# Mixture of experts by dispatch: each chosen expert's tokens gathered in memory instead of every expert on every token

## The chip, the cores and the metric

One NeuronCore of a Trainium2 chip. The metric is the device time of one execution in microseconds (us).

## The reference, cut to what matters

A gated cross-attention layer followed by a mixture-of-experts layer, in float32, for 8 sequences of 256 tokens with 128 channels:

```python
x = x + tanh(g_xattn) * attention(layernorm(x), ctx)      # 16 heads of 8, causal self + cross, two softmaxes
h = layernorm(x)                                          # [2048, 128]
probs = softmax(h @ router_w.T)                           # 8 experts
topk_w, sel = top_k(probs, 2)
combine = (one_hot(sel, 8) * topk_w[..., None]).sum(axis=1)
t = einsum('td,eid->tei', h, w1)                          # w1 [8, 512, 128]
y = t[..., 256:] * silu(t[..., :256])
x = x + tanh(g_ffn) * einsum('tei,ehi,te->th', y, w2, combine)   # w2 [8, 128, 256]
```

Six of the eight columns of `combine` are zero for each token.

## The kernel before

Both kernels are written by hand for the five engines, with semaphores: each engine runs its queue in order, and a function such as `pool_clear` is what that engine has queued for one step. PE is the matmul engine, DVE the vector engine, ACT the scalar engine, POOL the general engine; SP issues all DMAs.

**Attention** goes over 8 batches (`batches`, the middle ones in a hardware loop), each in 8 steps s = 0 to 7: four heads per step, self-attention in even steps, cross-attention in odd ones. PE computes scores three steps ahead (LEAD), DVE takes their row maxima (`dve_max`), POOL places them in a matrix (`pool_place_max`), PE turns and subtracts them two steps ahead (TURN), PE computes the shifted scores again, transposed, ACT takes the exponential, POOL clears the upper triangle of the diagonal blocks in even steps (`pool_clear`), and PE weighs the values one step later (`pe_weigh`, which waits for the clears). Scores go to two slots of PSUM in turn (`a_pair`): whatever uses a slot (scores, "project", "values", "out") has its number in a list (`a_names`), and PE may write a slot when the use two before has been read. In between, POOL and SP prepare the next batch's stacks through memory, and two steps of each batch (5 and 6) split one expert's weights into a rounded high part (`act_weights_high`) and a low part (`pool_weights_low`, L1174).

**Experts**: matmuls run on float32r operands, a high and a low part of each, with three products for each result. The tokens go in 4 chunks of 512. For each expert e and each half k of the inner width, `pe_chunk` computes gate and up (6 matmuls of 512 columns, L356), ACT takes silu, DVE multiplies by up (L524) and by the combine weight spread over the partitions by a matmul (L529), ACT and POOL split y (L575, L615), and `pe_down` adds three matmuls of 512 columns (L334) to one accumulator; so all 8 experts are computed for all tokens. The routing of a chunk (`dve_norm_chunk`, `dve_route`: second norm, logits, softmax, rank of each expert by comparison with every other) is done in pieces beside the chunk before it, that of chunk 0 in the last batch (`PREPARE_FIRST`). x is [128 tokens, 16 tiles, 128] in SBUF throughout.

## Time and profile before

| | us |
|---|---|
| three timed runs | 454.42, 458.94, 465.98; median 458.94 |
| the profiled execution | 450.16 |
| its span, first to last instruction | 448.4 |
| PE busy | 412.3 (92%) |
| DVE busy | 316.1 (70%) |
| ACT busy | 260.9 (58%) |
| POOL busy | 240.1 (54%) |
| mean granted clock of TensorE | 0.979 of full |

The rows further down come from the profiled execution, with times from the start of its span. "Busy" leaves out register, semaphore and DMA-issuing instructions; an idle time is given with the engine and line that ended it. A DMA is on the row of the engine that issues it, and its landing is told apart.

### The profile page before, as it was taken

The page shows a single profiled execution, that of the slowest core. Times are in us where ns is not written, and L with a number is a line of the kernel's source. Part 1 is how long each engine was busy: PE and PEld are TensorE (multiplying, and loading weights), DVE is VectorE, ACT ScalarE, POOL GpSimd, SP SyncE. Part 2 cuts the span into 40 slices and gives each one's busy share as a digit, 9 for nine tenths or more (in the row PEclk, how much of TensorE's full clock was granted, in tenths as well). Part 3 has the DMA queues.
Part 4 walks back from the last instruction along what each step waited for, and adds up shares of the span by engine and source line. Part 5 has one row for each costly group of instructions (what it writes and reads, how often), then busy time and mean ns, then how long its engine had stood idle before and what let it go on. Part 6 is the DMA issues. An engine that isn't in the chain of part 4 may idle for free.

```text
span 448.4 us, 11337 instructions
## 1 busy us (share of the span) xinstructions
PE 412.3 (92%) x3376; PEld 276.4 (62%) x3376; DVE 316.1 (70%) x574; ACT 260.9 (58%) x551; POOL 240.1 (54%) x470
## 2 busy tenths in 40 slices
PE   2499989899999999999999887889999999999996
PEld 1256655666666656656665464567677767776774
DVE  7765675775776758767767665597877877695664
ACT  2116768667776787777767664445444554445443
POOL 4704656456556563665555445255655656545552
PEclk9999999999999999999999995899999999999999
DMA  5620613513315125143161000000000000000000
GB/s 145 205 78 2 202 35 99 180 44 123 114 42 197 36 93 181 41 137 97 64 198 49 1 1 1 1 0 1 0 1 25 0 1 23 0 0 1 24 1 24
DMA packets 22432, 27.74 MB, mean 62 GB/s; under 512 B 2944, under 2 KB 16768, under 8 KB 22400
## 3 DMA queue, kind: packets, MB, share of 16 engines
q1 hardware_dynamic: 22400, 27.35, 19.2%
q8 instruction: 16, 0.26, 0.2%
q14 instruction: 16, 0.13, 0.1%
HBM read 17.90 MB, written 9.44 MB: 61 GB/s over the span
## 4 chain that ended last, share of the span: by engine, by line
PE 79%; DVE 5%; ACT 4%; issue 4%; POOL 3%; DMA 2%; SPq 1%; ACTq 0%; POOLq 0%; DVEq 0%
PE psum L356 18%; PE psum L733 12%; PE psum L334 11%; PE psum L670 10%; PE psum L659 4%; PE psum L771 4%; PE psum L711 3%; PE psum L742 3%; PE psum L652 2%; ACT probs L1017 2%; PE psum L653 2%; PE psum L376 2%; PE psum L714 2%; PE psum L777 2%; DVE rowmax L909 2%
## 5 line engine op out<-in xcount | busy, mean ns | idle before, releaser
L1017 ACT ACTIVATE probs<-psum 128x384 f32<-128x384 f32 (+1 forms) x256 | 126.1, 548 | 62.6 <-PE psum L669 35.7
L615 POOL TENSOR_TENSOR y_lo<-y,y_hi 128x512 fp32r<-128x512 f32 x63 | 82.0, 1301 | 68.0 <-ACT y_hi L575 66.6
L909 DVE TENSOR_REDUCE rowmax<-psum 128x6 f32<-128x768 f32 x64 | 61.3, 958 | 50.1 <-PE psum L659 45.5
L912 DVE TENSOR_REDUCE rowmax<-psum 128x4 f32<-128x1024 f32 x64 | 77.2, 1221 | 9.0 <-PE psum L653 6.4
L582 ACT ACTIVATE silu<-psum 128x512 f32<-128x512 f32 x64 | 38.2, 598 | 68.8 <-PE psum L356 68.4
L670 PE MATMUL psum<-qshift,kstack 32*128 32x256 f32 x384 | 70.2, 363 | 3.7 <-ACT full L1034 1.2
L524 DVE TENSOR_TENSOR gated<-silu,psum 128x512 f32<-128x512 f32 x64 | 43.9, 686 | 32.0 <-PE psum L356 29.3
L733 PE MATMUL psum<-probs,vext 128*32 128x256 f32 (+1 forms) x1024 | 65.4, 375 | 0.4 <-POOL probs L1159 0.4
L670 PEld LDWEIGHTS psum<-qshift,kstack 32*128 32x128 f32 x384 | 39.1, 190 | 38.6 <-ACT probs L1017 21.2
L1145 POOL CAST mpad<-rowmax 128x8 fp32r<-128x8 f32 x64 | 12.7, 198 | 89.7 <-DVE rowmax L918 48.6
L1159 POOL TENSOR_SCALAR_AFFINE_SELECT probs<-probs 128x256 f32<-128x256 f32 x128 | 49.2, 407 | 8.8 <-ACT probs L1017 8.6
L356 PE MATMUL psum<-x_hi,w_hi 128*128 128x512 f32 (+1 forms) x128 | 52.1, 407 | 0.0
L356 PE MATMUL psum<-x_hi,w_lo 128*128 128x512 f32 (+1 forms) x128 | 50.7, 396 | 0.0
L356 PE MATMUL psum<-x_lo,w_hi 128*128 128x512 f32 (+1 forms) x128 | 50.2, 392 | 0.0
L529 DVE TENSOR_TENSOR y<-gated,psum 128x512 f32<-128x512 f32 x64 | 44.0, 687 | 4.7 <-DVE gated L524 2.7
L575 ACT CAST y_hi<-y 128x512 fp32r<-128x512 f32 x64 | 39.2, 613 | 10.9 <-DVE y L529 10.6
L733 PEld LDWEIGHTS psum<-probs,vext 128*32 128x32 f32 x1024 | 27.8, 112 | 24.7 <-issue 9.0
L653 PE MATMUL psum<-kstack,qstack 32*128 32x256 f32 x256 | 33.3, 338 | 3.2 <-issue 1.3
L1040 ACT CAST qshift<-psum 128x256 fp32r<-128x256 f32 x64 | 24.3, 379 | 9.4 <-PE psum L714 9.4
L334 PE MATMUL psum<-y_hi,w_hi 128*128 128x512 f32 x64 | 28.5, 445 | 0.0
L356 PEld LDWEIGHTS psum<-x_hi,w_hi 128*128 128x128 f32 x128 | 24.1, 189 | 6.3 <-issue 1.0
L356 PEld LDWEIGHTS psum<-x_hi,w_lo 128*128 128x128 f32 x128 | 24.1, 189 | 5.6
(126 smaller groups left out, 748.6 us busy)
## 6 DMA issues: line engine op xcount, KB each, us to landing
parts<-part SPq DMA_DIRECT2D x32, 256.0 KB, 2.3
qstack<-parts SPq DMA_DIRECT2D x48, 128.0 KB, 2.8
kstack<-parts SPq DMA_DIRECT2D x48, 128.0 KB, 2.8
w_stage<-w12t SPq DMA_DIRECT2D x8, 384.0 KB, 3.4
x_all<-x SPq DMA_DIRECT2D x1, 896.0 KB, 5.8
out<-x_all SPq DMA_DIRECT2D x3, 256.0 KB, 2.5
ctxT<-ctx_in SPq DMA_DIRECT2D x8, 64.0 KB, 2.2
out<-x_all SPq DMA_DIRECT2D x2, 128.0 KB, 1.9
```

The costliest lines, as they stand in the source:

```text
L334: mm = nc.tensor.matmul(bank_out, w[:, e, col:col + C], yy[:, e % 2, k, :], start=e + k + i == 0, stop=e == NE - 1 and k == IT - 1 and i == 2)
L356: mm = nc.tensor.matmul(bank, w[:, e, col:col + P], xx[:, tok], start=i == 0, stop=i == 2)
L524: nc.vector.tensor_tensor(gated[:, k, :], silu[:, k, :], bank_up[k], ALU.mult)\
L529: nc.vector.tensor_tensor(y[:, e % 2, k, :], gated[:, k, :], bank_comb[e % 2], ALU.mult)\
L615: nc.gpsimd.tensor_tensor(y_lo[:, e % 2, k, :], y[:, e % 2, k, :], y_hi[:, e % 2, k, :].bitcast(F32), ALU.subtract).then_inc(y_split, 1)
L653: return nc.tensor.matmul(a[:, T * tile:T * (tile + 1)], q, k, start=True, stop=True)
L670: return nc.tensor.matmul(slot[:, T * tile:T * (tile + 1)], k, q, start=True, stop=True)
L733: mm = nc.tensor.matmul(bank_o[head_rows(j), T * attn + skip:T * (attn + 1)], vext[:, par, attn, key_tile, GH * g + j, :], pr, start=key_t ...
L909: op = nc.vector.tensor_reduce(rowmax[:, s % 4, heads, 0:3], slot[:, :, 0:3 * P].rearrange("p j (c k) -> p j c k", k=P), AX_X, ALU.max)
L912: op = nc.vector.tensor_reduce(rowmax[:, s % 4, heads, 0::3], slot.rearrange("p j (t k) -> p j t k", k=T), AX_X, ALU.max)
L1017: nc.scalar.activation(probs[:, GH * (s % 2) + j, 0:width], b_slot(b, name)[:, 0:width], ACT.Exp, scale=SCALE).then_inc(b_free, 1)
L1159: nc.gpsimd.affine_select(out=diagonal, in_=diagonal, compare_op=ALU.is_ge, fill=0.0, base=0, pattern=[[0, QT], [1, P]], channel_multiplie ...
```

## The change

Each token's normalized row is written twice into memory, once for each of its two experts. `slots[g]` has for each expert as many rows as the group has tokens; there are two groups, batches 0 to 5 and 6 to 7 (`GROUP_BATCHES`). Where a row goes is worked out per batch: the rank of a token among those that chose the same expert comes from three small matmuls on 0/1 matrices (`pe_ranks`), `dve_places` turns it into row numbers and weights, and POOL scatters with indirect DMAs of 128 rows of 130 numbers (`pool_scatter`, four per batch): 128 channels, the weight times the gate, the number of the result row. SP fills the rooms with empty rows ahead of it (`sp_empty`). In attention, the batch b norms batch b - 1 (`dve_norm_2` in s = 4 and 5, `pool_root_2` in s = 4, x turned in s = 6, logits in s = 7) and routes and scatters batch b - 2 (s = 1 to 4 on DVE, s = 5 on POOL). For this two names are added to the slots of PSUM (x2, route), "values" carries the ranks too, and batches 1 and 2 leave the hardware loop.

After attention PE runs 31 + 15 = 46 blocks. `dve_list` computes for each block its expert and its first row; SP reads the row from SBUF into a register and loads 128 rows into a ring of 8 buffers; PE reads the expert and takes the weights at that offset. In a block, x is the stationary operand and 512 columns of w1 move (three matmuls), y is turned back by two transposes, the way down has one matmul of 256 columns (both parts of w2 side by side) and one of 128 for each half, DVE adds the two parts, and POOL scatters the 128 result rows to `halves` by an indirect DMA. Rows of empty slots are dropped by its bounds check. At the end SP loads each token's two results, DVE and POOL add them to x, and SP stores. The routing of the last two batches goes beside the first 17 blocks (`dve_tail`, `pe_tail`). The diff, cut to its core:

```diff
+GROUP_BATCHES = (6, 2)
+GROUP_START = (0, 6)
+CAP = tuple(T * n for n in GROUP_BATCHES)
+BLOCKS = tuple((TOPK * cap + NE * (P - 1)) // P for cap in CAP)
+NBLOCK = sum(BLOCKS)
+KMAX, MMAX = max(BLOCKS), max(CAP) // P
+ROW = C + 2
+EMPTY_ROW = NTOK * TOPK
...
+        def pool_root_2(pool, u):
+            pool.wait_ge(norm_step, NORM * u + 2 * QT + 1)
+            pool.nop(nofuse=True)
+            nc.gpsimd.tensor_tensor(rstd2[:, :], vareps2[:, :], minus_half[:, 0:QT], ALU.pow).then_inc(rooted2, 1)
...
+        def pool_scatter(pool, u, par):
+            pool.wait_ge(place_step, PLACE * (u + 1))
+            pool.wait_ge(doubled, u + 1)
+            pool.wait_ge(numbered, u + 1)
+            pool.wait_ge(emptied[par], 16 * (u - par) + 32)
+            pool.nop(nofuse=True)
+            for t in range(QT):
+                for c in range(TOPK):
+                    nc.gpsimd.indirect_dma_start(slots[group_of(u)], bass.IndirectOffsetOnAxis(
+                        index[:, par, c, t:t + 1], 0), xrow[:, par, t, c, :], None).then_inc(scattered[par], 16)
+        def sp_empty(sp, u, par):
+            g = group_of(u)
+            if is_first(u):
+                sp.wait_ge(consts, 3)
+                for gg in range(2):
+                    sp.dma_start(slots[gg][0:P, :], empty[:, :]).then_inc(empty_block, 16)
+            if not (isinstance(u, int) and u < 2):
+                sp.wait_ge(emptied[par], 16 * (u - par))
+                sp.nop(nofuse=True)
+            rooms = slots[g][P:, :].rearrange("(e j p) r -> p e j r", p=P, e=NE)
+            for t in range(QT):
+                sp.dma_start(rooms[:, :, bass.ds(QT * (u - GROUP_START[g]) + t, 1), :].rearrange("p e j r -> p e (j r)"),
+                             empty[:, :].unsqueeze(1).to_broadcast([P, NE, ROW])).then_inc(emptied[par], 16)
...
+        def pe_block_turn_x(pe, n):
+            pe.wait_ge(x_loaded[n % 8], 16 * uses(n, 8))
+            if n < 2:
+                pe.wait_ge(a_free, A_ALL)
+            else:
+                pe.wait_ge(x_split, n - 1)
+            nc.tensor.transpose(bank_x[n % 2][:, 0:P], xblk[:, n % 8, 0:C], ident[:, :]).then_inc(x_turned, 1)
+        def pe_block_expert(pe, n):
+            g, k = block_of(n)
+            pe.wait_ge(listed, LIST * (g + 1))
+            return pe.value_load(block_expert[0:1, g, k:k + 1], min_val=0, max_val=NE - 1)
+        def pe_block_up(pe, n, e):
+            pe.wait_ge(x_split, n + 1)
+            if n == 0:
+                pe.wait_ge(w_lo_done, 2 * NE)
+            if n >= 2:
+                pe.wait_ge(y_ready, n - 1)
+            for i, (x, part) in enumerate(((x_hi, 0), (x_lo, 0), (x_hi, 1))):
+                mm = nc.tensor.matmul(bank_up[n % 2], x[:, n % 2, :], w_parts[:, bass.ds(e, 1), part, 0:2 * INTER],
+                                      start=i == 0, stop=i == 2)
+            mm.then_inc(up_ready, 1)
+        def pe_block_turn_y(pe, n):
+            pe.wait_ge(y_ready, n + 1)
+            if n < 2:
+                pe.wait_ge(b_free, B_ALL)
+            else:
+                pe.wait_ge(y_split, n - 1)
+            for k in range(IT):
+                mm = nc.tensor.transpose(bank_y[n % 2][:, P * k:P * (k + 1)], y[:, n % 2, P * k:P * (k + 1)], ident[:, :])
+            mm.then_inc(y_turned, 1)
+        def pe_block_down(pe, n, e):
+            pe.wait_ge(y_split, n + 1)
+            if n == 0:
+                pe.wait_ge(o_copied, NB * NG)
+            else:
+                pe.wait_ge(out_ready, n)
+            for k in range(IT):
+                cols = slice(2 * INTER + C * k, 2 * INTER + C * (k + 1))
+                nc.tensor.matmul(bank_down[:, 0:2 * C].rearrange("p (h c) -> p h c", h=2),
+                                 y_hi[:, n % 2, P * k:P * (k + 1)], w_parts[:, bass.ds(e, 1), :, cols]
+                                 .rearrange("p a h c -> p (a h) c"), start=k == 0, stop=False, skip_group_check=True)
+                mm = nc.tensor.matmul(bank_down[:, 0:C], y_lo[:, n % 2, P * k:P * (k + 1)],
+                                      w_parts[:, bass.ds(e, 1), 0, cols].rearrange("p a c -> p (a c)"), start=False,
+                                      stop=k == IT - 1, skip_group_check=True)
+            mm.then_inc(down_ready, 1)
...
+            experts = {}
+            for n in range(2):
+                pe_block_turn_x(pe, n)
+                if n == 0:
+                    pe_weigh(pe, NB - 1, 1, STEPS - 1)
+            experts[0] = pe_block_expert(pe, 0)
+            for n in range(NBLOCK + 2):
+                if n < NBLOCK:
+                    pe_block_up(pe, n, experts[n])
+                if n + 1 < NBLOCK:
+                    experts[n + 1] = pe_block_expert(pe, n + 1)
+                for name in TAIL:
+                    if TAIL_AT[name] == n:
+                        pe_tail(pe, name)
+                if 0 <= n - 1 < NBLOCK:
+                    pe_block_turn_y(pe, n - 1)
+                if 0 <= n - 2 < NBLOCK:
+                    pe_block_down(pe, n - 2, experts.pop(n - 2))
+                if n + 2 < NBLOCK:
+                    pe_block_turn_x(pe, n + 2)
...
+                dve_block_split_x(dve, n)
+            for n in range(NBLOCK + 2):
+                if n < NBLOCK:
+                    dve.wait_ge(silu_ready, n + 1)
+                    if n >= 2:
+                        dve.wait_ge(y_turned, n - 1)
+                    nc.vector.scalar_tensor_tensor(out=y[:, n % 2, :], in0=silu[:, n % 2, :],
+                                                   scalar=xblk[:, n % 8, C:C + 1], in1=bank_up[n % 2][:, INTER:],
+                                                   op0=ALU.mult, op1=ALU.mult).then_inc(y_ready, 1)
+                if 0 <= n - 1 < NBLOCK:
+                    m = n - 1
+                    dve.wait_ge(y_rounded, m + 1)
+                    if m >= 2:
+                        dve.wait_ge(down_ready, m - 1)
+                    nc.vector.tensor_tensor(y_lo[:, m % 2, :], bank_y[m % 2][:, 0:INTER],
+                                            y_hi[:, m % 2, :].bitcast(F32), ALU.subtract).then_inc(y_split, 1)
+                if 0 <= n - 2 < NBLOCK:
+                    m = n - 2
+                    dve.wait_ge(down_ready, m + 1)
+                    if m >= 4:
+                        dve.wait_ge(returned[m % 4], 16 * uses(m - 4, 4))
+                    nc.vector.tensor_reduce(out_sb[:, m % 4, :], bank_down[:, 0:2 * C].rearrange("p (h c) -> p c h", h=2),
+                                            AX_X, ALU.add).then_inc(out_ready, 1)
+                if n + 2 < NBLOCK:
+                    dve_block_split_x(dve, n + 2)
...
+        def pool_blocks(pool):
+            for n in range(NBLOCK + 2):
+                if 0 <= n - 2 < NBLOCK:
+                    m = n - 2
+                    pool.wait_ge(out_ready, m + 1)
+                    nc.gpsimd.indirect_dma_start(halves, bass.IndirectOffsetOnAxis(
+                        xblk[:, m % 8, C + 1:ROW].bitcast(U32), 0), out_sb[:, m % 4, :], None,
+                        bounds_check=EMPTY_ROW - 1, oob_is_err=False).then_inc(returned[m % 4], 16)
...
+        def sp_blocks(sp):
+            whole = halves[0:NTOK * TOPK, :].rearrange("(p t c) d -> p t c d", p=P, c=TOPK)
+            for n in range(NBLOCK):
+                g, k = block_of(n)
+                if k == 0:
+                    sp.wait_ge(listed, LIST * (g + 1))
+                    sp.wait_ge(empty_block, 32)
+                    for par in range(2):
+                        sp.wait_ge(scattered[par], scatters_of_parity(NB if g else GROUP_START[1], 0))
+                if n >= 8:
+                    sp.wait_ge(returned[n % 4], 16 * uses(n - 8, 4))
+                row = sp.value_load(block_row[0:1, g, k:k + 1], min_val=0, max_val=NE * CAP[g])
+                sp.dma_start(xblk[:, n % 8, :], slots[g][bass.ds(row, P), :]).then_inc(x_loaded[n % 8], 16)
+                if n == BLOCKS[0] + 7:
+                    for j in range(4):
+                        sp.wait_ge(returned[j], 16 * len(range(j, BLOCKS[0], 4)))
+                    first = slice(0, GROUP_TILES)
+                    sp.dma_start(pairs[:, first, :, :], whole[:, first, :, :]).then_inc(pairs_in[0], 16)
...
+                routed = has_routed(b)
                 if s == 4 and not last:
                     if not first:
                         dve.wait_ge(weighed, STEPS * b)
-                    dve_values(dve, 1 - par, a_slot(b, "values"), a_at(b, "values"))
+                    dve_values(dve, 1 - par, a_slot(b, "values"), a_at(b, "values"),
+                               (values_read, 1) if routed else (a_free, 1))
+                if s == 4 and routed:
+                    dve.wait_ge(a_ready, a_at(b, "values") + 1)
+                    dve_places(dve, b - 2, par, 0, a_slot(b, "values")[:, 0, T:], last, a_free, a_at(b, "values") + 1)
+                if s == 4 and not first:
+                    dve_norm_2(dve, b - 1, 1 - par, 0)
+                if s == 5 and not first:
+                    dve_norm_2(dve, b - 1, 1 - par, 1)
+                if s == 6 and not first:
+                    dve_copy_x(dve, a_slot(b, "x2")[:, 0, :], a_ready, a_at(b, "x2") + 1, a_free)
+                if s == 7 and not first:
+                    dve_logits(dve, b - 1, a_slot(b, "route")[:, 0, :], a_ready, a_at(b, "route") + 1, a_free)
+                if s in (1, 2, 3) and routed:
+                    dve_route(dve, b - 2, par, s - 1)
+                if last and s in (5, 6, 7):
+                    dve_list(dve, 0, s - 5)
...
-                if last:
+                if first:
                     pool_expert_constants(pool, s)
-                    if s == 2:
-                        pool_root_experts(pool, 0)
-                    if s == 5:
-                        pool_split_x(pool, 0)
+                if s == 4 and not first:
+                    pool_root_2(pool, b - 1)
+                    pool_number(pool, b - 1, 1 - par)
+                if s == 5 and has_routed(b):
+                    pool_scatter(pool, b - 2, par)
                 if s in (5, 6):
...
             run(eng, 0, 0, first=True)
-            with eng.Fori(0, NB // 2 - 1) as i:
-                run(eng, 2 * i + 1, 1)
-                run(eng, 2 * i + 2, 0)
+            run(eng, 1, 1)
+            run(eng, 2, 0)
+            with eng.Fori(0, NB // 2 - 2) as i:
+                run(eng, 2 * i + 3, 1)
+                run(eng, 2 * i + 4, 0)
```

## Rows read from the trace of the kernel before

**Rows 1.** The windows: stretches of the span; busy us (instructions) per engine, granted clock, DMA share, GB/s:

```profile
...
174.94:204.36 29.42, 28.84 (x338) 18.64 (x338) 21.22 (x31) 22.23 (x50) 16.89 (x48) 1.00 0.32 103
...
284.50:444.00 159.50, 156.61 (x670) 113.24 (x668) 119.59 (x242) 76.08 (x141) 88.97 (x70) 1.00 0.02 6
...
```

**Rows 2.** The timeline of PE, the last matmuls of attention:

```profile
...
276.01 1.11 PE L742 MATMUL psum<-ident,o_sb 128*128 128x128 f32 x4
...
```

**Rows 3.** The timeline of PE in the expert stage: start, us, engine, line, operation:

```profile
...
420.32 0.39 PE L356 MATMUL psum<-x_hi,w_hi 128*128 128x512 f32 x1
...
420.55 0.39 PE L356 MATMUL psum<-x_lo,w_hi 128*128 128x512 f32 x1
...
```

**Rows 4.** The timeline of PE in a steady batch:

```profile
...
182.09 0.86 PE L733 MATMUL psum<-probs,vext 128*32 128x256 f32 x16
...
183.47 0.36 PE L711 MATMUL psum<-qstack,identr 128*128 128x256 f32 x1
183.67 0.34 PE L714 MATMUL psum<-identr,mpad 128*128 128x128 f32 x2
183.84 0.62 PE L742 MATMUL psum<-ident,o_sb 128*128 128x128 f32 x4
...
```

**Rows 5.** Groups of instructions by line and shape, 146 to 212 us: busy, mean ns, idle:

```profile
...
L1040 ACT CAST qshift<-psum 128x256 fp32r<-128x256 f32 x18 | 6.8, 380 | 0.0
...
L938 DVE TENSOR_TENSOR ynorm<-psum,rden 128x128 f32<-128x128 f32 x9 | 2.6, 291 | 0.4
...
L949 DVE TENSOR_TENSOR proj_b<-psum,bvp_sb 128x256 f32<-128x256 f32 x2 | 0.8, 424 | 0.0
...
```

**Rows 6.** DMA issues by line: count, KB each, us to landing:

```profile
...
x_all<-x SPq DMA_DIRECT2D x1, 896.0 KB, 5.8
out<-x_all SPq DMA_DIRECT2D x3, 256.0 KB, 2.5
...
out<-x_all SPq DMA_DIRECT2D x2, 128.0 KB, 1.9
...
```

**Rows 7.** The timeline of SP, the stacks and what follows them:

```profile
...
173.98 1.80 SPq L1276 DMA_DIRECT2D kstack<-parts  x3
185.67 0.55 SPq L1284 DMA_DIRECT2D ctxT<-ctx_in  x1
...
```

**Rows 8.** The timeline of DVE, preparation of the first chunks:

```profile
...
257.58 0.60 DVE L419 TENSOR_SCALAR xn<-x_all,meanvar,rstd 128x128 f32<-128x128 f32 x2 [0.45 <-POOL rstd L598]
...
269.17 0.19 DVE L441 SCALAR_TENSOR_TENSOR logit<-psum,top 128x32 f32<-128x32 f32 x1
...
298.74 2.16 DVE L419 TENSOR_SCALAR xn<-x_all,meanvar,rstd 128x128 f32<-128x128 f32 x2
```

**Rows 9.** The timeline of DVE in a steady batch, s = 4 and s = 3:

```profile
...
174.94 0.69 DVE L923 TENSOR_TENSOR vext<-psum,bvp_sb 128x512 f32<-128x512 f32 x1 [0.31 <-PE psum L777]
...
197.67 0.96 DVE L909 TENSOR_REDUCE rowmax<-psum 128x6 f32<-128x768 f32 x1 [2.45 <-PE psum L659]
...
```

**Rows 10.** The timeline of POOL in a steady batch, s = 5 and 6:

```profile
...
179.07 0.32 POOL L1167 TENSOR_TENSOR y_sb<-ynorm 128x64 f32<-128x64 f32 x1
179.35 1.00 POOL L1174 TENSOR_TENSOR w_lo<-w_stage,w_hi 128x384 f32 x1
180.30 1.48 POOL L1159 TENSOR_SCALAR_AFFINE_SELECT probs<-probs 128x256 f32<-128x256 f32 x4
...
```

**Rows 11.** Groups of instructions of POOL, the whole span: busy, mean ns, idle:

```profile
...
L615 POOL TENSOR_TENSOR y_lo<-y,y_hi 128x512 fp32r<-128x512 f32 x63 | 82.0, 1301 | 68.0 <-ACT y_hi L575 66.6 <-PE psum L334 1.3
...
L1145 POOL CAST mpad<-rowmax 128x8 fp32r<-128x8 f32 x64 | 12.7, 198 | 89.7 <-DVE rowmax L918 48.6 <-PE psum L669 35.5 <-DVE rowmax L912 4.4
...
L598 POOL TENSOR_TENSOR rstd<-vareps,minus_half 128x4 f32<-128x4 f32 x4 | 4.2, 1059 | 0.0
...
```

**Rows 12.** The windows of two stretches of the last batch:

```profile
...
254.00:257.00 3.00, 2.39 (x24) 1.08 (x26) 1.85 (x2) 2.17 (x5) 1.94 (x5) 0.78 0.00 0
270.00:282.00 12.00, 9.14 (x63) 4.97 (x59) 5.38 (x16) 3.83 (x9) 5.08 (x9) 0.50 0.00 1
...
```

More of the change, by code:

```diff
@@ L967, in dve_batch @@
                     dve_max(dve, ab, a_s, 0, a_slot(b, ("s", s, 0)))
-                if last and (s, 0) in PREPARE_FIRST:
-                    step, *piece = PREPARE_FIRST[s, 0]
-                    step(dve, 0, *piece)
                 if ahead:
```

878 lines of the change are left out of this document (473 added, 405 removed).

## The prediction, made before the changed kernel was run

> **What bounds the kernel now.** I read the windows first, to see which engine is full in which stretch, then one steady batch of attention engine by engine (in each timeline the idle time before a group and its releaser are what to look at), then the last batch, then the expert stage.
>
> The span falls into two parts that have little to do with each other. Attention runs to about 277.1 us, the end of the transposes at 276.01 [rows 2] (start, batch 0, six batches with a period of 29.42 us, a shorter last one) and the expert stage from there to 448.4. In a steady batch PE is busy 28.84 of 29.42 us, and in the expert stage 156.61 of 159.5 us: PE bounds both, DVE and POOL have room in both [rows 1]. In the expert stage the chip computes all 8 experts for all 2048 tokens, 576 matmuls of 512 columns, spaced 0.23 us (starts at 420.32 and 420.55, and so on) [rows 3]; only 2 of 8 experts count for a token. That is the work that the change takes out. The price is paid in the attention stage, on engines that have room in the mean but are in PE's loop step by step.
>
> **The expert stage, as it would be.** 46 blocks take the place of 64 units (4 chunks x 8 experts x 2 halves of the inner width). On PE a block has three matmuls of 512 columns (3 x 0.23), two transposes of y and one of x (four in 0.62 us with 0.28 for one by itself: 0.11 each) and two of 256 and two of 128 columns for the way down (0.22 from a 256-wide start to the next, 0.09 for a 128-wide one) [rows 3, 4]: 0.69 + 0.33 + 0.62 = 1.64 us. DVE has three operations 256 wide out of PSUM and one 128 wide, 3 x 0.42 + 0.29 = 1.56 us; ACT has 2 x 0.38 + 0.3 = 1.1 us [rows 5]. None of these is the pace, I think. The ring of 8 row buffers is: block n is loaded only after block n - 8 has been scattered to memory. From the last DVE step of block n - 8 to the transpose of block n lie four iterations less 1.1 us (DVE's sum ends some 2.5 us after its iteration's first matmul: matmuls 0.9, silu 0.4, then three DVE operations of 0.4; the transpose of x starts at 1.4). In that time must pass: POOL's indirect DMA (c, below, 1.1 us), its landing (plain transfers of 128 and 256 KB land in 1.9 and 2.5 us: 2.5), SP's read of a register (no row shows one; from 0 to the 0.6 us that SP needs for a DMA, I take 0.4), SP's issue (three in 1.80 us: 0.6) and the landing of the load (2.4) [rows 6, 7]. So 4T - 1.1 = 7.0, T = 2.05 us. PE reads a register too in each iteration, between its matmuls; I take T = 2.15. Bounds: 1.7 us (DVE and PE work with signals between them) and 2.75 us (below). 46 x 2.15 = 99 us.
>
> To that come: the start of it, in which PE can do nothing (the list of blocks on DVE 0.9 us, SP 1.0, landing 2.4, transpose, rounding and split 0.9): 5 us. The routing of the last two batches and the second list, some 17 us of DVE work in the first 17 iterations, of which the 0.6 us that DVE has over in each hide 10: 7 us; POOL's two bursts of four scatters: 3 us. The load of 1.5 MB of results in the middle, on the queue on which the blocks' rows come: 896 KB land in 5.8 us and 256 KB in 2.5 [rows 6], so some 9 us, of which the ring hides 3: 6 us. The end: last block through the pipeline 3, scatter 1.1 + 2.5, SP 0.6, load of 256 KB 2.5, two additions of 256 columns 1.0, issue and store of 128 KB 2.5: 13 us. The stage is then 5 + 99 + 7 + 3 + 6 + 13 = 133 us, against 171.3 us from 277.1 to the end now: 38 us gained.
>
> **Attention, as it would be.** Each batch from the third on gets the routing of the batch two before it, and every batch but the first gets the norm of the one before. On DVE: norm 0.8 + 0.6 us, copy 0.42, logits 0.4, probabilities and ranks 0.6 + 1.2 + 0.9, places and weights ten small operations, 2.1: 7.0 us (operations of up to 64 elements take some 0.19 us, of 128 elements 0.29) [rows 5, 8]. DVE has 29.42 - 21.22 = 8.2 us over in a batch [rows 1], so the mean hides it. The steps don't: the largest idle piece, 2.45 us, stands at the start of s = 3, and 3.8 us of the new work (ranks 0.9, places 2.1, norm 0.8) come in s = 3 and 4, where DVE waits 0.31 us before the values and little else [rows 9]. Behind them is queued: the row maxima of s = 5, the output of s = 5, and on POOL, whose `pool_root_2` in s = 4 waits for that norm, everything after it.
>
> POOL is where it bites. In s = 5 it waits for the maximum, adds y, and then, in the kernel before, goes on at once: w_lo 1.00 us, four clears 1.48 us, which end at 181.78; PE's weighing of these probabilities starts at 182.09, so the slack is 0.3 us [rows 4, 10]. The change puts four indirect DMAs between the addition of y and w_lo. The trace has no indirect DMA. Its generation on POOL lies between 0.2 us (the smallest copy) and 1.3 us (the largest subtraction); it can't be below nothing, since POOL does nothing for it now. I take 1.1 us, nearest to the power of 128x4 elements, 1.06 us, which also costs much for few elements [rows 11]. Four make 4.4 us. The addition of y itself comes later by DVE's delay: DVE leaves s = 4 at 179.4 instead of 175.6, both maxima and the normalization make that 182.1, the output 182.6, y 183.0 instead of 179.4: 3.6 us. So PE's weighing is late by 3.6 + 4.4 - 0.3 = 7.7 us in each full batch, and PE has nothing else to do, since its queue is in order. Five batches (2 to 6): 38.5 us. Batch 7 gets the scatters too, but loses the preparation of the first chunk, which it carries now: 5 us. Batch 1 has the norm alone: 0.5 us. The small matmuls on PE lie in these stalls. The granted clock stood at half for the 12 us from 270 to 282, where PE had been waiting again and again, and short of full from 254 to 257 [rows 12]; stalls of this size will do so too, a part of it hidden by the stall of the next batch: 3 us. Attention ends at 277.1 + 38.5 + 5 + 0.5 + 3 = 324 us.
>
> The Trainium skill, "DMA: Bandwidth & Descriptors", section on latency and other measured facts, puts the first byte of a DMA that GpSimd generates at about 1 us and says that it is the emission by its cores. With that as c, an estimate from the page, the stalls would be 2 us less in all. The same section has a floor of about 600 ns for a register load (`tensor_load`): with it, instead of my 0.4, T would be 2.1 by the ring, by an estimate from the page. Nothing in this trace shows either.
>
> SP's new work (two DMAs of 0.5 MB per batch that empty slots) is issued after the stacks of the next batch, when SP waits for the next batch start (its next issue comes 10 us later) [rows 7], and the DMA engines are busy 32% of the time [rows 1]: nothing.
>
> **The sum.** 324 + 133 = 457 us of span; with the 1.8 us between span and time of the profiled execution (450.16 and 448.4) 459 us. Against 450.16 that is 2.0% slower. The three timed runs have their median at 458.94, 1.95% above the profiled one; by the same ratio my forecast is 468 us. A difference under about 2% can't be told from none here, so the forecast stands on that line.
>
> **Rivals.**
> - Faster, the other side. POOL generates the 128 descriptors in about the time of a small operation, c = 0.4 us, and DVE's lateness is half hidden by the lead of three steps with which scores are made: each full batch then loses 1.8 + 1.6 = 3.4 us, attention ends at 277.1 + 6 x 3.4 = 297.5. The ring turns faster, T = 1.75, 80.5 us; start 5, extras 7, load 4, end 12: 108.5. Span 406, time 408, scaled 415. For it: POOL's rows of small copies at 0.2 us. Against it: the power at 1.06 us. It decides from c below about 0.9 us together with T below 2.0: the sum is then under that of before by more than 2%.
> - The clock is at its lower level through the blocks. PE would work 1.64 of 2.15 us and wait in each iteration. In the stretch 254 to 257 it was busy 2.39 of 3 us and the granted clock fell to 0.78 on average [rows 12]; against it, in the steady batches it stays at 1.00 although the small matmuls leave it waiting often. At 1.2 GHz a block's PE work is some 2.6 us, T = 2.75, 28 us more: 487, scaled 497.
> - The ring is slower than I think: landing of scattered rows over 4 us, or POOL's generation over 2 us. T = 2.7 to 3, 25 to 39 us more: about 490 to 505 scaled. To it I count this rule: the Trainium skill, "SBUF — State Buffer", says that while VectorE runs an operation that uses both ports, GpSimd can't write descriptors. What the rows show of such a struggle: two normalizations take 0.60 us with POOL idle and 2.16 us beside POOL's subtraction [rows 8]. As a mechanism of this kernel it would add the 1.56 us to each of the 8 batches' norm and scatter, 12 us, 480 scaled.
> - The change doesn't do what it says: all 46 blocks run whatever the routing is, also empty ones, so there is no case in which data spare or add any. If SP or PE lost time in register reads of several us each, the blocks would be paced by them and it would be the case above.
>
> **Chances.** Forecast 0.43, of which half within 2% and half slower; faster rival 0.30; low clock 0.17; slow ring (with the port rule, 0.03 of it) 0.10. So faster 0.30, same 0.20, slower 0.50. The forecast's own range is 452 to 484, from c of 0.8 to 1.3 and T of 2.0 to 2.3. The whole range goes down to the faster rival, 415, and up over the low clock, 500.
>
> **What would show it.** In the profile after: the period of the full batches (37 us by the forecast, 33 by the faster rival), with PE idle before the weighing of s = 6 and POOL as releaser; gaps on POOL between the addition of y and w_lo, a quarter of which is c; in the blocks, the distance of two first matmuls (2.15 us), what PE waits for before the transpose of x (a DMA, if the ring sets the pace; DVE or ACT, if not), and the granted clock. I am wrong if the batches keep 30 us (then the gain of 38 us stands almost whole), or if the blocks take over 2.5 us each.

## The result, and the profile after

| | before | changed |
|---|---|---|
| median of the timed runs, us | 456.68 (450.72 to 465.98) | 477.50 (475.55 to 482.83) |
| span of the profiled run, us | 448.4 | 476.4 |
| last transposes of attention end at, us | 277.1 | 348.0 |
| from there to the end, us | 171.3 | 128.4 |
| mean granted clock | 0.979 | 0.858 |

The changed kernel is slower: ratio 1.054, 95% interval 1.041 to 1.066. Some executions of one kernel come out up to 5% slower than its fastest, so every ratio here and below is of the fast ones alone, and their median (here 452.6 and 476.8 us) stands in brackets behind the median of all where the two differ. The forecast was slower by 2.0%: a span of 457 us, 468 us for the median. The expert stage gained 42.9 us (forecast: 38), and attention lost 70.9 us (forecast: 47).

The page of the changed kernel: engines, the clock by slices, the scatters of attention (L574) and of the blocks (L842).

```profile
span 476.4 us, 11563 instructions
...
PE 372.3 (78%) x3222; PEld 245.6 (52%) x3222; DVE 307.6 (65%) x782; ACT 233.4 (49%) x563; POOL 238.3 (50%) x509
...
PEclk9999999999769859975697599589659898899896
...
L842 POOL DMA_INDIRECT halves<-out_sb,xblk x46 | 45.6, 991 | 46.9 <-DVE out_sb L823 37.2
...
L574 POOL DMA_INDIRECT slots<-xrow,index x32 | 31.5, 985 | 11.6 <-issue 8.9
```

PE is no longer full, and its clock is not either. The windows of four whole batches, of a stretch of late blocks and of the two parts of the span, divided at 348.6 us, 0.6 us behind the last transposes (busy us and instructions of PE, PEld, DVE, ACT, POOL; granted clock; DMA share; GB/s):

```profile
122.00:164.00 42.00, 34.80 (x345) 22.03 (x345) 27.14 (x63) 22.93 (x52) 22.18 (x53) 0.83 0.38 103
164.00:205.30 41.30, 35.14 (x347) 21.87 (x345) 27.26 (x63) 23.11 (x52) 22.04 (x53) 0.79 0.40 109
205.30:255.60 50.30, 37.25 (x351) 23.35 (x347) 27.22 (x63) 23.07 (x53) 22.06 (x53) 0.74 0.33 90
255.60:297.00 41.40, 34.96 (x345) 21.77 (x343) 27.10 (x63) 23.08 (x52) 22.03 (x53) 0.79 0.41 106
...
420.00:440.00 20.00, 19.48 (x113) 13.96 (x112) 15.18 (x45) 10.84 (x34) 10.84 (x12) 1.00 0.25 65
...
0.00:348.60 348.60, 280.32 (x2723) 177.99 (x2723) 225.91 (x507) 186.10 (x418) 179.02 (x445) 0.85 0.40 107
348.60:476.40 127.80, 91.94 (x499) 67.62 (x499) 81.70 (x276) 47.34 (x145) 59.29 (x64) 0.87 0.24 71
```

Against [rows 1] the batch is 41.3 us and not 29.42, the clock 0.79 and not 1.00, and one batch is 50.3 us. PE in one batch, from s = 4 to the next s = 0:

```profile
293.77 0.33 PE L975 MATMUL psum<-identr,mpad 128*128 128x128 f32 x2
295.94 0.66 PE L1003 MATMUL psum<-ident,o_sb 128*128 128x128 f32 x4 [1.83 <-DVE rowmax L1173]
...
297.53 1.94 PE L994 MATMUL psum<-probs,vext 128*32 128x256 f32 x16
...
302.25 0.61 PE L924 MATMUL psum<-mask_qk,identb 128*128 128x256 bf16 x2
306.33 1.51 PE L994 MATMUL psum<-probs,vext 128*32 128x256 f32 x16 [3.48 <-POOL probs L1429]
...
312.02 1.84 PE L994 MATMUL psum<-probs,vext 128*32 128x256 f32 x16
313.79 0.39 PE L935 MATMUL psum<-qshift,kstack 32*128 32x256 f32 x2
```

Two matmuls of 256 columns (L935, L918, L972) take 0.58 us between 296.5 and 313 and 0.39 after it: in this stretch the chip grants the lower of the two levels, 1.2 and not 2.4 GHz (granted clock 0.50):

```profile
297.00:313.00 16.00, 12.53 (x104) 7.63 (x106) 7.58 (x15) 6.32 (x14) 9.54 (x19) 0.50 0.49 104
```

It begins behind the wait of 1.83 us and holds through the wait of 3.48 us; of 41 us some 17 run so. In the last batch, where no scores of a next batch stand in PE's queue, PE waits 8.99 us for the same clears. POOL in the same batch is the forecast's picture, with a scatter each 1.27 us (0.96 to 1.06, and 0.30 idle; the first one starts 0.58 us after the work before it):

```profile
298.07 0.32 POOL L1437 TENSOR_TENSOR y_sb<-ynorm 128x64 f32<-128x64 f32 x1 [0.41 <-DVE ynorm L1202]
298.97 1.06 POOL L574 DMA_INDIRECT slots<-xrow,index  x1 [0.58 <-issue]
300.33 0.96 POOL L574 DMA_INDIRECT slots<-xrow,index  x1 [0.30 <-issue]
...
302.86 0.96 POOL L574 DMA_INDIRECT slots<-xrow,index  x1 [0.30 <-issue]
303.85 1.00 POOL L1444 TENSOR_TENSOR w_parts<-w_stage,w_parts 128x384 f32 x1
304.80 1.48 POOL L1429 TENSOR_SCALAR_AFFINE_SELECT probs<-probs 128x256 f32<-128x256 f32 x4
```

In the batch of 50.3 us two engines stand still without any releaser ("issue"), at the point where the hardware loop jumps back; PE, then POOL:

```profile
222.11 0.69 PE L935 MATMUL psum<-qshift,kstack 32*128 32x256 f32 x2 [2.61 <-issue]
226.63 0.47 PE L934 MATMUL psum<-qshift,kstack 32*128 32x128 f32 x2 [3.83 <-issue]
```

```profile
223.18 0.40 POOL L1388 COPY xnT<-xnT_all 128x256 f32 x1 [2.66 <-issue]
```

In the expert stage, POOL's scatters, first fence, show the pace of late blocks (1.67 us each); the second has PE's long waits: the start, routing of batch 7 beside the early blocks (twice), the rows of a block behind POOL's second burst of scatters, load of the results:

```profile
433.69 0.98 POOL L842 DMA_INDIRECT halves<-out_sb,xblk  x1 [0.70 <-issue]
435.36 0.98 POOL L842 DMA_INDIRECT halves<-out_sb,xblk  x1 [0.69 <-issue]
437.03 0.98 POOL L842 DMA_INDIRECT halves<-out_sb,xblk  x1 [0.69 <-issue]
```

```profile
351.69 0.47 PE L607 MATMUL psum<-ident,xblk 128*128 128x128 f32 x1 [3.67 <-DMA xblk<-slots]
...
377.89 0.41 PE L330 MATMUL psum<-ident,xrow 128*128 128x128 f32 x2 [3.63 <-DVE xrow L380]
...
391.26 0.17 PE L349 MATMUL psum<-picked,ones 128*128 128x16 bf16 x1 [2.62 <-DVE picked L444]
...
409.40 0.48 PE L607 MATMUL psum<-ident,xblk 128*128 128x128 f32 x1 [3.94 <-DMA xblk<-slots]
...
446.53 0.33 PE L607 MATMUL psum<-ident,xblk 128*128 128x128 f32 x1 [4.10 <-DMA xblk<-slots]
```

The wait of 3.63 us has the same cause as the late weighings of attention. PE waits for DVE's normalized rows, DVE waited 2.96 us for POOL's `rstd` of batch 7, and POOL came to it only behind the four scatters of batch 6:

```profile
375.28 0.96 POOL L574 DMA_INDIRECT slots<-xrow,index  x1 [0.30 <-issue]
376.27 0.74 POOL L555 TENSOR_TENSOR rstd<-vareps,minus_half 128x2 f32<-128x2 f32 x1
```

### The profile page after: what moved, and what is told of

Its sections match the earlier page's. It is cut to its first block, busy times and chain, and to the rows that moved or that the text cites. A ratio compares the mean times of both kernels' runs of the same rounds, so it can differ in the third digit from the quotient of the medians.

```text
span 476.4 us, 11563 instructions
## 1 busy us (share of the span) xinstructions
PE 372.3 (78%) x3222; PEld 245.6 (52%) x3222; DVE 307.6 (65%) x782; ACT 233.4 (49%) x563; POOL 238.3 (50%) x509
## 4 chain that ended last, share of the span: by engine, by line
PE 47%; DVE 18%; POOL 13%; issue 12%; DMA 6%; ACT 2%; SPq 0%; DVEq 0%; POOLq 0%; ACTq 0%
PE psum L994 12%; PE psum L935 8%; PE psum L924 4%; DVE rowmax L1173 4%; POOL slots L574 3%; PE psum L1032 3%; DVE rowmax L1176 3%; PE psum L1003 3%; POOL halves L842 3%; DMA halves<-out_sb,xblk 3%; DMA xblk<-slots 2%; PE psum L623 2%; PE psum L972 2%; POOL probs L1429 2%; PE psum L1040 2%
## 5 line engine op out<-in xcount | busy, mean ns | idle before, releaser
L935 PE MATMUL psum<-qshift,kstack 32*128 32x256 f32 x384 | 70.6, 389 | 4.3 <-issue 2.6
L842 POOL DMA_INDIRECT halves<-out_sb,xblk x46 | 45.6, 991 | 46.9 <-DVE out_sb L823 37.2
L935 PEld LDWEIGHTS psum<-qshift,kstack 32*128 32x128 f32 x384 | 39.3, 208 | 43.2 <-issue 25.1
L994 PEld LDWEIGHTS psum<-probs,vext 128*32 128x32 f32 x1024 | 30.5, 123 | 58.5 <-POOL probs L1429 32.2
L623 PE MATMUL psum<-w_parts,x_hi 128*128 x92 | 44.1, 481 | 0.0
L918 PE MATMUL psum<-kstack,qstack 32*128 32x256 f32 x256 | 37.6, 377 | 1.1 <-issue 0.8
L574 POOL DMA_INDIRECT slots<-xrow,index x32 | 31.5, 985 | 11.6 <-issue 8.9
L648 PE MATMUL psum<-w_parts,y_hi 128*128 x92 | 29.8, 375 | 4.4 <-DVE out_sb L823 4.0
L1003 PE MATMUL psum<-ident,o_sb 128*128 128x128 f32 x128 | 23.7, 316 | 11.4 <-DVE rowmax L1173 11.3
L808 DVE SCALAR_TENSOR_TENSOR y<-silu,xblk,psum 128x256 f32<-128x256 f32 x46 | 22.0, 478 | 15.2 <-ACT silu L723 11.2
L723 ACT ACTIVATE silu<-psum 128x256 f32<-128x256 f32 x46 | 17.7, 384 | 22.4 <-PE psum L623 22.4
L924 PE MATMUL psum<-mask_qk,identb 128*128 128x256 bf16 x128 | 28.5, 310 | 0.0
L711 ACT CAST x_hi<-psum 128x128 fp32r<-128x128 f32 x46 | 12.3, 267 | 32.4 <-PE psum L607 32.0
L972 PE MATMUL psum<-qstack,identr 128*128 128x256 f32 x64 | 26.9, 420 | 0.0
```

The costliest lines, as they stand in the source:

```text
L574: nc.gpsimd.indirect_dma_start(slots[group_of(u)], bass.IndirectOffsetOnAxis(index[:, par, c, t:t + 1], 0), xrow[:, par, t, c, :], None).t ...
L623: mm = nc.tensor.matmul(bank_up[n % 2], x[:, n % 2, :], w_parts[:, bass.ds(e, 1), part, 0:2 * INTER], start=i == 0, stop=i == 2)
L842: nc.gpsimd.indirect_dma_start(halves, bass.IndirectOffsetOnAxis(xblk[:, m % 8, C + 1:ROW].bitcast(U32), 0), out_sb[:, m % 4, :], None, bo ...
L918: return nc.tensor.matmul(a[:, T * tile:T * (tile + 1)], q, k, start=True, stop=True)
L924: mm = nc.tensor.matmul(diagonal, identb[:, :], mask_qk[:, :].unsqueeze(1).to_broadcast([P, QT, P]), start=False, stop=True, skip_group_ch ...
L935: return nc.tensor.matmul(slot[:, T * tile:T * (tile + 1)], k, q, start=True, stop=True)
```

## The experiments

Fifteen kernels, in four groups; each group shared runs of the kernel before on its chip. Ratios are to those runs, with 95% intervals. A period is the distance between two issues of ctxT, one per batch.

### The scatters: left out, or moved

**e1** leaves out the 24 scatters of batches 0 to 5 in attention (the blocks of these batches work on empty rows; once at the start, SP fills `halves` with empty rows too); all else stays. The diff shows its core.

```diff
-nc.gpsimd.indirect_dma_start(slots[group_of(u)], ...).then_inc(scattered[par], 16)
+pool.nop().then_inc(left_out[par], 1)      # batches 0 to 5
```

> Leaves out the 24 scatters of attention (the rows of batches 0 to 5 never reach memory; their blocks compute on empty rows). In the changed kernel a full batch takes 41.5 us against 29.4. Theory A: POOL's four scatters (5.1 us), and the lower clock that follows the stall of PE, make most of it: without them the period falls to 33 to 34 us and the whole by 6 x 8 = 45 us, to about 430. Theory B: DVE's new work in steps 3 and 4 is what binds and the scatters lie beside it: the period stays at 39 us or more and the whole falls by 15 us at most.

Measured: 447.9 us (440.2), 0.971 (0.963 to 0.978). Three periods are 34.1 us and the one with the jump of the hardware loop (see e4) 37.3. The periods are theory A's; the whole fell by 37 us against the changed kernel's 476.8, not by 45.

**e2** keeps all work and moves the scatters: two to the start of s = 7, two to s = 1 of the next batch, where POOL has idle time and little stands behind it.

```diff
-                if s == 5 and has_routed(b):
-                    pool_scatter(pool, b - 2, par)
+                if s == 7 and has_routed(b):
+                    pool_scatter(pool, b - 2, par, range(QT) if last else range(1))
+                if s == 1 and has_routed(b) and not (isinstance(b, int) and b == 2):
+                    pool_scatter(pool, b - 3, 1 - par, range(1, QT))
```

> Same work; two scatters at the start of step 7 and two at the start of step 1 of the next batch, ahead of waits of POOL of some 2.8 us each, instead of four in step 5 ahead of the clears. Theory A: the cost was the place, not the work: almost as fast as without scatters, period about 34 us, total about 435. Theory B: as before within 10 us. If what counts is POOL's mean load, nothing changes either.

Measured: 442.8 us (441.8), 0.974 (0.967 to 0.980), faster than before. Beside e1 (440.2) the 24 scatters cost next to nothing where POOL has room: their place was the fault, not their number.

**e3** is e2 with `dve_places` in two pieces, two operations in s = 4 and eight in s = 6.

> As the one with moved scatters, and DVE's places are cut: the two operations that read PSUM stay in step 4, the other eight (1.5 us) go to step 6. If DVE's lateness after step 4 is a term of its own (PE waits 1.83 us for a row maximum in step 5 of each batch), the period falls by another 1 to 2 us, total 6 to 10 us less than with moved scatters. If DVE's mean load binds, nothing.

Measured: 447.0 us (445.0), 0.984 (0.977 to 0.991): no gain over e2. In the profiled execution, the longest of four (451.8 us), one period is 32.2 us, but the one with the jump 47.2.

### The loop

**e4** is the changed kernel with the loop over batches 3 to 6 written out.

```diff
-            with eng.Fori(0, NB // 2 - 2) as i:
+            for i in range(NB // 2 - 2):
```

> The changed kernel with attention's hardware loop written out (batches 3 to 6). In its trace one batch of the five took 50.3 us instead of 41.5, with PE idle 2.6 and 3.8 us for nothing that the profile shows, where the loop jumps back. If the jump (instructions fetched anew) costs it: 9 us less, 468. If it is something else, such as the queue of DMAs in front of the instructions, the gap stays, here or elsewhere.

Measured: 471.5 us (469.4), 1.036 (1.027 to 1.045). The periods from batch 3 on are now 40.8 to 40.9 us; the batch of 50 us is gone, and no idle time without a releaser above 0.7 us is left on PE or POOL in these batches. **e6** (the same with the moved scatters of e2) gave no gain:

> The scatters split in two pairs and moved to s = 7 and s = 1 (as in the second experiment, 442.8 us), with the attention loop written out. If the jump of the loop costs what the first experiments show (3.2 us in the batch in which it lies), 439 us, 0.963 of before; if the written-out form costs elsewhere what it saves there, 443 us.

Measured: 445.4 us (444.7), 0.979 (0.966 to 0.991). The jump's batch is no longer apart, but three periods are 37.5 us where e2 had 35.7, 34.3 and, with the jump, 37.5: here the lower clock takes s = 6, 7 and the next s = 0 of each of them (16 matmuls of the weighing in 1.94, 1.51 and 1.9 us), in e2 a part of that.

### The clock

To keep PE busy while it waits, matmuls that compute nothing were put into its queue; they write a place in PSUM that the next real matmul overwrites. **e5** is the changed kernel with 5 of them in s = 5 and 15 ahead of the weighing in s = 6 to 7.

> The changed kernel as it is, with 20 matmuls of 256 columns (0.35 us each by the rows of the projections) that compute nothing, put on PE into the two places of each batch from the third on where it waits: 5 ahead of the transposes of the output in s = 5 (PE waited 1.83 us there, and afterwards its matmuls took twice as long for 17 us), 15 ahead of the weighing that waits for the scatters and the clears. The computation is whole. Theory A (part of the lost time is TensorE's clock after the waits): the granted clock of the batches rises from 0.79 to above 0.95, 16 matmuls of the weighing take 0.86 us again and not 1.5 to 1.9, and the period falls from 41.3 to 37 to 38.5 us, 18 to 26 us in all, against the changed kernel. Rival B (POOL's scatters and clears alone set the period, the clock is only what PE shows while it waits): the clock rises, the period stays at 41 us, within 5 us of the changed kernel. Rival C: the fill is longer than the waits and delays PE, 3 to 10 us slower.

Measured: 479.9 us, 1.058 (1.047 to 1.070): the clock rose to 0.917 and the time did not fall. The timeline of PE shows why: the 5 stand behind the wait, and one takes 0.44 us (two records each), so that they hold PE 2.2 us longer; and the 15 take longer than the wait that they stand in: 10.1 us lie between the weighings of s = 5 and s = 6, where the changed kernel has 8.8 to 9.2. That is rival C.

```profile
120.98 2.43 PE L981 MATMUL psum<-wqk_sb 128*128 128x256 f32 x10 [1.76 <-DVE rowmax L1183]
```

**e7** does the same to e6, with 5 in s = 5.

> As the kernel with moved scatters and the loop written out, and 5 matmuls of 256 columns that compute nothing on PE ahead of the transposes of s = 5, where it waits 1.84 us for DVE's places and norm and then works at the lower clock for some 6 us. Theory A: the clock stays up, the period falls from 34.2 to 31.5 to 32.5 us, so 432 to 436 us against 439 to 443 without the fill. Rival: no difference, the waits of DVE behind it set the period.

Measured: 436.4 us, 0.962 (0.951 to 0.972), 8 us less than e6, although this fill too stands behind the wait.

**e9** is e4 with the fill only in the waits, 4 ahead of the wait for PSUM, 11 ahead of the wait for the clears; **e10** is e6 with the first of the two.

```diff
+                if r == 1 and has_routed(b):
+                    pe_fill(bank_o[:, T:2 * T], 4)      # matmuls wqk x wqk, overwritten later
                 pe_a_wait(pe, b, f"out{r}")
```

> The changed kernel with the attention loop written out (471.5 us), and idle matmuls on PE once more, this time only in the waits: the fill of the experiment before stood behind the wait of s = 5 and took 0.44 us for each matmul, so it held PE for 2.2 us there and 1.4 us too long in s = 7. Here 4 (1.8 us) stand ahead of the wait for PSUM in s = 5, 11 (4.9 us) ahead of the weighing of s = 6. Theory A (the clock costs part of the period): by the step times, the step after the scatters falls from 5.7 to 3.7 us and the next from 4.1 to 3.2 us, so 2.9 us in each of five batches, 13 to 17 us: 455 to 459 us. Rival B (POOL alone sets the period): 468 to 474 us.

Measured: 453.4 us (451.8), 0.995 (0.991 to 1.000), against 471.5 us (469.4) without it.

> Moved scatters, loop written out (445.4 us), and 4 idle matmuls (1.8 us) ahead of the wait for PSUM in s = 5. Theory A: the steps from s = 6 on take 3.7, 3.7 and 3.2 us and not 5.3, 5.7 and 4.1, with nothing paid for the fill: 4.5 us in each of five batches, 420 to 428 us. Rival: the wait that the lower clock now covers (DVE in s = 7 and s = 0) comes out, 434 to 440 us.

Measured: 425.9 us, 0.938 (0.932 to 0.945), against 445.4 us (444.7) without it. A window of one batch each, e4, e9, e10:

```profile
177.32:218.16 40.84, 35.02 (x349) 21.88 (x348) 26.89 (x62) 22.98 (x53) 22.16 (x53) 0.79 0.43 110
```

```profile
137.90:175.89 37.99, 36.35 (x381) 24.77 (x377) 26.51 (x63) 22.68 (x53) 22.23 (x53) 1.00 0.45 118
```

```profile
162.48:195.35 32.87, 31.51 (x359) 20.66 (x355) 26.62 (x63) 22.68 (x53) 22.18 (x54) 1.00 0.51 136
```

DVE, ACT and POOL do the same in all three. The distance from one weighing of PE to the next, in us, splits the batch by steps (s = 0 to 7):

| | 0 | 1 | 2 | 3 | 4 | 5 | 6 | 7 | sum |
|---|---|---|---|---|---|---|---|---|---|
| before | 3.25 | 3.97 | 5.06 | 3.70 | 3.84 | 3.10 | 3.35 | 3.10 | 29.4 |
| e10: routing, scatters moved, clock kept | 3.25 | 3.97 | 4.90 | 3.70 | 4.47 | 5.06 | 3.83 | 3.70 | 32.9 |
| e9: scatters in s = 5, clock kept | 3.25 | 3.98 | 4.89 | 3.70 | 4.47 | 5.06 | 8.93 | 3.70 | 38.0 |
| e4: as changed, loop written out | 4.12 | 3.97 | 4.90 | 3.70 | 4.47 | 5.36 | 8.64 | 5.68 | 40.8 |

From row to row: 3.5 us for the routing and norm (0.9 of them, an estimate, are PE's own new matmuls: it is busy 31.51 us in e10's window, 4 x 0.44 of that with the fill, against 28.84 before), 5.1 us for the scatters (four at 1.27 us), 2.8 us for the clock, the last behind the wait for POOL, in s = 7 and 0, where PE is the bound again.

The five full batches together, from the first weighing of batch 2 to that of batch 7, take 148.3 us before, 190.3 in e9, 204.8 in e4 and 215.9 in the changed kernel: 42.0 us for the work and its place, 14.5 for the clock, 11.2 for the loop.

**e13** and **e14** ask whether the loop's jump costs by itself: e9 and e10 with the loop kept.

> The changed kernel with its hardware loop kept, and the hidden fill of 4 and 11 idle matmuls (453.4 us with the loop written out). One batch of the changed kernel took 50 us and not 41: the one in which the loop jumps back. Theory L (the jump costs by itself, whatever the clock is): one period of 46 to 48 us among periods of 38 us, 459 to 463 us in all. Rival (the long batch comes from PE's lower clock at that moment): all periods 38 us, 452 to 456 us.

> Moved scatters and the hidden fill of 4, with the hardware loop kept (425.9 us with it written out). Theory L: one period 3 to 9 us longer than 32.9 us, 429 to 435 us. Rival: all periods 32.9 us, 424 to 427 us.

Measured: 460.3 us, 1.016 (1.008 to 1.023), periods of 38.8, 38.5 and, with the jump, 44.0 us; and 430.0 us, 0.949 (0.943 to 0.956), periods of 33.3, 33.2 and, with the jump, 36.8 us. So the batch with the jump is 3.6 to 5.5 us longer than its neighbours where the other waits are filled, and theory L holds in kind (in e13 the batch is 2 us shorter than it said). POOL in e13 shows the same halt as the changed kernel. PE then waits 2.77 us for POOL, and its clock falls all the same:

```profile
216.34 0.40 POOL L1398 COPY xnT<-xnT_all 128x256 f32 x1 [2.58 <-issue]
```

```profile
219.00:225.00 6.00, 5.49 (x36) 3.98 (x37) 1.60 (x5) 2.18 (x5) 1.44 (x6) 0.50 0.00 1
```

In e14 too the granted clock is 0.53 from 201 to 204.5 us, behind the jump. A part of the 3.6 to 5.5 us is therefore again the clock; these runs don't part the two. The other batches are 0.3 to 0.8 us longer in the loop than written out.

### What else could be late

**e8** is e6 with the split places of e3, **e15** that with a hidden fill of 2.

> Moved scatters, loop written out, and DVE's places in two pieces (two operations in s = 4, eight in s = 6), so that PE's wait in s = 5 falls from 1.84 us to about 0.3. If the missing gain of the split by itself came from the loop's jump (one period of 47 us there, 32.2 in another), 430 to 436 us; if the split only moves the wait, 439 to 445 us.

> Moved scatters, split places, loop written out (434.7 us), and a hidden fill of 2 idle matmuls (0.9 us) in s = 5, where the split leaves PE a shorter wait than the 1.8 us without it. If the clock is what the split kernel still lost (16 matmuls of the weighing at 1.5 to 1.9 us in some batches), the periods fall to 31.5 to 32.5 us and the time to 419 to 425 us; if other waits come out in its place (rows of kstack, 1.8 us in one batch), 426 to 434 us.

Measured: 434.7 us in e8 (no ratio for this one: its times are 428.0 and three of 434.5 to 435.3), and 426.0 us, 0.941 (0.935 to 0.947), in e15. The split gives some 11 us by the medians of all where the clock falls otherwise, and nothing over e10: in e15's profiled execution, the longest of five (432.0 us), three periods are 32.1 to 33.2 us, but in one batch the clock fell all the same (36.1 us).

In e8, PE waited for the last stack, and SP issues the empty slots 0.1 us behind it:

```profile
157.59 0.80 PE L920 MATMUL psum<-kstack,qstack 32*128 32x256 f32 x4 [2.64 <-DMA kstack<-parts]
```

```profile
150.69 1.80 SPq L1576 DMA_DIRECT2D kstack<-parts  x3
152.59 1.17 SPq L591 DMA_DIRECT2D slots<-empty  x2
```

**e11** issues the empties at the start of the batch, **e12** besides loads the 1.5 MB of results from ScalarE's queue.

> Moved scatters, split places, loop written out (434.7 us), and SP issues the two transfers of empty slots (520 KB each) at the start of the batch, ahead of the stacks, and not right behind them. In the kernel before this PE waited for kstack<-parts 0.2 to 2.6 us in s = 5 and 6, and the empties were issued 0.1 us behind the last kstack. Theory D (the empties delay the last stack): those waits fall to below 0.3 us, the period by 1 to 3 us, 422 to 430 us. Rival (the stack is late because of POOL's parts, not of the empties): 432 to 437 us.

> The kernel with the empties early, and the load of the 1.5 MB of results in the expert stage issued from ScalarE's queue and not from SP's. PE waited 4.1 us for the rows of a block behind this load. If the place in SP's queue makes that wait, it falls below 1 us and the kernel gains 3 to 4 us against the one before; if it is the transfer's share of the DMA engines, the wait stays at 3 to 4 us and the time within 1 us.

Measured: 438.0 us (433.5), 0.955 (0.946 to 0.965), and 441.0 us, 0.973 (0.967 to 0.979): no gain from either; why e12 is slower than e11 was not found. A wait for kstack stayed in e11:

```profile
161.31 0.79 PE L920 MATMUL psum<-kstack,qstack 32*128 32x256 f32 x4 [1.77 <-DMA kstack<-parts]
```

But that doesn't clear the empties. In e11 they run ahead of POOL's parts, and the first stack of the next two batches is issued 13.6 and 12.9 us after ctxT, where e8 has 10.2; PE has new waits for nothing that the profile shows:

```profile
87.38 0.47 PE L917 MATMUL psum<-kstack,qstack 32*128 32x128 f32 x2 [2.17 <-issue]
```

So the move seems to have put the transfers in the way of others (an inference from these times), and whether they delay the last stack in their old place stays open.

The wait of a block's rows behind the load of the results (4.10 us in the changed kernel) is 3.10 us in e11 with SP's queue and 2.09 in e12 with ScalarE's:

```profile
409.58 0.33 PE L609 MATMUL psum<-ident,xblk 128*128 128x128 f32 x1 [2.09 <-DMA xblk<-slots]
```

That is between the two outcomes that the expectation named, and the question about the queue stays open.

## Why the prediction missed

**Direction and mechanism.** Slower was right, and the named causes are there: PE waits in s = 5 behind DVE's places and norm, and ahead of the weighing of s = 6 behind POOL's scatters. e1 and e2 show the second, the rows of PE above and e8 the first. The size was not right: the span is 476.4 us, not 457. The median, 477.5 us, lies in the forecast's own range (452 to 484), but by luck: that range came from c and T, and the miss came from neither.

**The step that failed** is the clock's term of the sum, "stalls of this size will do so too, a part of it hidden by the stall of the next batch: 3 us". It is 2.8 us in each steady batch by the table (0.6 was priced), 14.5 us in the five, and e4 against e9 gives 17.6 us by the medians in brackets, 13.2 by the spans. The forecast had read [rows 12], which show the fall of the clock behind waits, but it priced them once, for the whole stage, where each steady batch has a stretch of 17 us at the lower level. That term and one that was not in the sum at all, the loop's jump (7 us by the medians in brackets of the changed kernel and e4, 11.3 us by their spans, a part of it the clock behind the jump), make up nearly all of the 24 us by which attention ended later than forecast: 11.5 and 11.2 us. The rest is 3.5 us more for the five batches' own work (42.0 for 38.5), less about 2 us in the last batch (5 forecast, 2.8 measured to its last transposes). With clock and jump taken away (e9), the last transposes end at 323.7 us, where the forecast has 324; that they meet so closely is luck, as the forecast has 3 us for the clock and e9 a batch 1 that is 3.4 us longer than the changed kernel's.

**The other terms of attention.** DVE's lateness at the addition of y: 3.6 us forecast; counted from the weighing of s = 0, y is added after 22.84 us in e4 and e9 and after 20.04 before, so 2.8. The weighing of s = 6 is then 8.0 us late (7.7 forecast), and another 0.6 us comes in s = 7, where the forecast had nothing for PE's own new matmuls. The scatters: c = 1.1 us forecast, 1.27 measured with the gap between two, so 5.1 for 4.4, and the slack of 0.3 us didn't show. The estimate from the Trainium skill, "DMA: Bandwidth & Descriptors", latency section (about 1 us to the first byte) is near the 0.96 to 1.06 us for which the instruction holds POOL; what was missing in both is the 0.30 us between two. "Nothing" for SP's empties was not shown: e11 only moved the conflict.

**The expert stage**, 128.4 us against 133, is near as a sum by luck, and wrong in its parts. The pace of blocks is 1.67 us late in the stage, not 2.15: PE is busy 19.48 of 20 us there, so PE sets the pace and not the ring of buffers. The forecast had counted PE's work in a block rightly, 1.64 us, but took the ring for the bound; its terms came out smaller (0.34 us for SP's issue and nothing visible for the register, not 0.6 and 0.4; 1.8 us for a load, not 2.4). 46 x 1.67 = 77 us for 99. What the forecast put beside it was too little: the rest is 51 us and not 34. The rows show the start, the two waits in the routing of batch 7 and the load (3.67, 3.63, 2.62 and 4.10 us), and POOL's last burst, behind which PE waits 3.94 us:

```profile
396.79 0.98 POOL L842 DMA_INDIRECT halves<-out_sb,xblk  x1 [2.04 <-DVE out_sb L823]
398.07 0.97 POOL L574 DMA_INDIRECT slots<-xrow,index  x1 [0.30 <-issue]
...
401.88 0.96 POOL L574 DMA_INDIRECT slots<-xrow,index  x1 [0.30 <-issue]
403.14 0.99 POOL L842 DMA_INDIRECT halves<-out_sb,xblk  x1 [0.30 <-DVE out_sb L823]
```

For 6.35 us no block's result leaves, and the next loads wait for that. These waits add up to 18.0 us; how the rest of the 51 us divides was not tested by an experiment. The scatters of batches 6 and 7 were left in their place in all fifteen kernels.

**The rivals.** The low clock came, but above all in attention. In the blocks it was no steady state: the late window has 1.00, the whole stage 0.87, as the clock falls for a while behind the long waits. The faster rival was right on the pace (T below 2.0) and fails on c, which it needed below 0.9 us. The ring was not slow; PE waits long for its rows only at the start, behind a burst of scatters and behind the load. Nor did the struggle over ports show: 31 of the 32 scatters of tokens held POOL for 0.96 to 1.06 us (one 1.23), and each of the 16 row normalizations took DVE 0.34 to 0.35 us.

**Of the jump** the Trainium skill, "Runtime: NRT & Kernel Launch", section on instruction fetch, says that a taken branch to a page that isn't at hand stops the engine until it is fetched. The idle times without a releaser on PE and POOL (2.6 to 3.8 us) and their absence in e4 agree; that it is the fetch was not measured.

## What to carry to other kernels

Ahead of pricing new work on an engine that has room in the mean, find the step in which it would stand between two engines' work; the same four scatters cost 5.1 us in one step and next to nothing in two others. Price each wait of PE with what the clock takes afterwards, in every repetition of the loop: here 2.8 us behind waits of 1.8 and 3.5 us. Where such a wait can't be removed, matmuls that compute nothing, put ahead of the wait and about as long as it, give that back (19 us from e6 to e10, which with the scatters moved and the loop written out is 6% faster than the kernel before, from a change that was 5% slower). Behind the wait they cost what they take: e7 kept 8 us of the gain, e5 none.

## What the runs showed of the hardware

- A wait of PE of 1.8 us in a stretch of small matmuls was followed by 10 to 17 us at the lower clock in the changed kernel, where a second wait of 3.5 us lay in them, and by 3 to 14 us in e2 and e6, after waits of the same size; why so unlike was not found. Filled with idle matmuls, the batches of e9's and e10's windows had a granted clock of 1.00 throughout.
- An indirect DMA of 128 rows (130 or 128 numbers each) holds POOL for about 1 us (0.96 to 1.23 in the trace of the changed kernel), and the next starts 1.27 us after its start.
- The batch with the jump back of the hardware loop, with some 700 matmuls of PE in its body, was 3.6 to 5.5 us longer than its neighbours with the other waits filled, 9 us without, with some us at the lower clock behind the jump in both.
- Reading a register for each block on PE and on SP did not show: the late blocks ran at PE's matmul pace, 1.67 us.
